# Splitting two interaction products into five parts in a recommendation tower, with new issue orders on three engines

## The edit

`interact` gets an optional part: part 0 does the waits and the first of the five products, the others one product each, and the last signals. Tiles 1 and 2 are issued so; tile 0 and tile 3 are issued whole. Beside this all three lists are put in another order from the start on, with other places for the small filling products (`keep_busy_*`, nine before and nine after). No computation is added or left out. The core of the diff:

```diff
@@ TensorE @@
-            def interact(i):
...
+            def interact(i, part=None):
+
+                if not part:
...
-                for c in range(WIDE):
+                for c in range(WIDE) if part is None else (part,):
                     mm = nc.tensor.matmul(o_bank(i)[:], z_qp[0:FILLED, i, c].rearrange("p j g -> p (j g)"),
                                           wl_sb[0:FILLED, c, :], start=(c == 0), stop=(c == WIDE - 1))
-                mm.then_inc(o_ready, 1)
+                if c == WIDE - 1:
+                    mm.then_inc(o_ready, 1)
...
```

More of the change, by code:

```diff
@@ L613, in _ @@
             nc.scalar.activation(warm_sb[:], eps_sb[:], ACT.Sqrt)
-            copy_ws()
             std_dense()
             take_dense_1(0)
-            take_dense_1(1)
+            copy_ws()
+            copy_gram()
             copy_emb(0)
[L619 to L622, removed]
             copy_emb(1)
             copy_emb(2)
+            std_u(0)
+            take_dense_1(1)
+            scale_dense()
+            take_dense_1(2)
+            take_dense_1(3)
+            copy_mix(0)
             std_u(1)
             square_bank(0)
-            std_bank(0)
-            take_dense_1(3)
-            scale_dense()
             copy_emb(3)
             std_u(2)
+            copy_mix(1)
+            std_bank(0)
+            square_bank(1)
             std_u(3)
-            copy_mix(1)
+            std_bank(1)
+            copy_emb(4)
+            copy_mix(2)
             scale_wl(0)
-            scale_wl(1)
[L636 to L641, removed]
-            scale_wl(2)
[L643 to L648, removed]
-            copy_emb(6)
[L650 to L655, removed]
+            square_bank(2)
+            std_u(4)
+            copy_z(0)
+            copy_mix(3)
+            std_bank(2)
+            copy_emb(5)
+            scale_wl(1)
+            copy_z(1)
+            square_bank(3)
+            std_bank(3)
+            copy_mix(4)
+            scale_wl(2)
+            copy_z(2)
+            std_u(5)
+            square_bank(4)
+            copy_emb(6)
+            copy_mix(5)
             std_bank(4)
@@ L658, in _ @@
             std_u(6)
-            copy_mix(5)
             copy_z(3)
+            scale_wl(3)
+            square_bank(5)
+            std_bank(5)
             std_u(7)
-            square_bank(5)
-            scale_wl(4)
-            std_bank(5)
+            copy_emb(8)
             copy_mix(6)
             copy_z(4)
-            copy_emb(8)
+            std_u(8)
             square_bank(6)
+            copy_mix(7)
             std_bank(6)
+            copy_emb(9)
             copy_z(5)
-            copy_mix(7)
@@ L672, in _ @@
-            std_u(8)
+            scale_wl(4)
             square_bank(7)
-            copy_emb(9)
+            std_bank(7)
+            copy_mix(8)
+            copy_z(6)
+            std_u(9)
+            copy_emb(10)
             std_out(0)
[L676 to L679, removed]
             copy_z(7)
-            copy_emb(10)
+            square_bank(8)
             copy_bank(8)
-            square_bank(8)
             copy_mix(9)
+            std_bank(8)
@@ L700, in _ @@
             copy_mix(11)
-            scale_z(1)
+            copy_z(9)
+            std_u(12)
             square_bank(11)
-            std_u(12)
             copy_bank(11)
-            copy_z(9)
-            std_bank(11)
+            std_out(1)
             copy_mix(12)
             copy_emb(13)
+            scale_z(1)
+            std_bank(11)
             copy_z(10)
+            std_u(13)
             square_bank(12)
             copy_bank(12)
-            relu_pair(0)
-            std_u(13)
@@ L1006, in add_dense_1 @@
                                         d1[:, :, P * i:P * i + P], ALU.add).then_inc(h1_added, 1)
-            centre_wsit()
             centre_ws()
             centre_wsi()
-            scale_ws()
+            clear_pads()
+            centre_wsit()
             dense_stats()
             place_wsi(0)
-            clear_pads()
             weigh_u(0)
+            place_wsi(1)
+            take_sc()
+            dense_norm()
             sum_u(0)
[L1017 to L1021, removed]
             split_bias()
             weigh_u(1)
+            scale_rows(0)
+            place_x(0)
             sum_u(1)
[L1025 to L1028, removed]
+            scale_ws()
+            sum_dense()
             weigh_u(2)
             sum_u(2)
+            scale_rows(1)
+            place_wsi(2)
             scale_rows(2)
-            place_wsi(3)
[L1033 to L1039, removed]
+            sum_bank(0)
+            norm_bank(0)
+            weigh_u(3)
+            sum_u(3)
+            place_x(1)
+            sum_bank(1)
+            norm_bank(1)
+            weigh_u(4)
+            place_wsi(3)
+            sum_u(4)
             scale_rows(3)
+            sum_bank(2)
             copy_z(0)
[L1042 to L1045, removed]
             norm_bank(2)
+            scale_rows(4)
+            weigh_u(5)
             copy_z(1)
-            weigh_u(5)
-            scale_rows(4)
-            sum_u(5)
             sum_bank(3)
             norm_bank(3)
+            sum_u(5)
             scale_rows(5)
+            take_sums()
+            sum_bank(4)
             weigh_u(6)
@@ L1056, in _ @@
             sum_u(6)
-            sum_bank(4)
-            place_x(2)
             norm_bank(4)
             weigh_u(7)
+            take_dense_sum()
+            copy_z(3)
+            sum_bank(5)
+            scale_rows(6)
             sum_u(7)
-            copy_z(3)
-            scale_rows(6)
-            sum_bank(5)
+            norm_bank(5)
             scale_rows(7)
-            norm_bank(5)
+            weigh_u(8)
+            sum_u(8)
             copy_z(4)
-            take_const()
[L1069 to L1074, removed]
-            count_out(0)
[L1076 to L1081, removed]
+            scale_rows(8)
+            place_x(2)
+            sum_bank(6)
+            copy_z(5)
+            norm_bank(6)
+            weigh_u(9)
+            take_const()
+            sum_u(9)
+            sum_bank(7)
+            norm_bank(7)
+            copy_z(6)
+            count_out(0)
             scale_rows(9)
             copy_z(7)
-            place_x(3)
+            norm_out(0)
             weigh_u(10)
+            sum_bank(8)
             sum_u(10)
-            sum_bank(8)
             scale_rows(10)
             norm_bank(8)
-            sum_bank(9)
             weigh_u(11)
@@ L1102, in _ @@
             sum_u(12)
+            copy_z(9)
             scale_rows(12)
+            count_out(1)
+            norm_out(1)
             sum_bank(11)
-            add_dense_pair(0)
-            norm_bank(11)
-            copy_z(10)
             weigh_u(13)
             sum_u(13)
+            norm_bank(11)
+            scale_rows(13)
+            copy_z(10)
+            add_dense_pair(0)
             sum_bank(12)
-            scale_rows(13)
+            place_x(3)
+            norm_bank(12)
             copy_z(11)
-            add_dense_pair(1)
             weigh_u(14)
             sum_u(14)
-            norm_bank(12)
             scale_rows(14)
             sum_bank(13)
+            add_dense_pair(1)
             weigh_u(15)
@@ L1121, in _ @@
             norm_bank(13)
+            sum_bank(14)
+            weigh_u(16)
+            scale_rows(15)
             copy_z(12)
-            scale_rows(15)
-            weigh_u(16)
             sum_u(16)
-            sum_bank(14)
+            scale_rows(16)
+            norm_bank(14)
             copy_z(13)
-            norm_bank(14)
-            scale_rows(16)
+            sum_bank(15)
+            sum_bank(16)
+            norm_bank(15)
+            copy_z(14)
+            norm_bank(16)
             count_out(2)
             norm_out(2)
[L1132 to L1136, removed]
             copy_z(15)
@@ L1425, in layer_3 @@
                 mm.then_inc(y_summed, 1)
-            sum_wsi()
+            project_dense()
+            turn_pairs(0)
             dense_1(0)
             turn_ws()
-            project_dense()
-            turn_pairs(0)
+            dense_1(1)
             sum_gram()
-            dense_1(1)
             embed(0)
+            turn_pairs(1)
+            sum_wsi()
+            embed(1)
             dense_1(2)
+            turn_pairs(2)
+            turn_dense()
+            dense_1(3)
             mix_bank(0)
-            turn_dense()
@@ L1453, in _ @@
-            keep_busy_u(4)
-            fold_const()
+            embed(4)
             project_bank(2)
+            keep_busy_t(5)
+            mix_bank(3)
+            turn_pairs(5)
             z_step(1)
[L1457 to L1461, removed]
             embed(5)
             project_bank(3)
-            keep_busy_t(6)
+            keep_busy_j(4)
             turn_pairs(6)
             mix_bank(4)
-            embed(6)
@@ L1468, in _ @@
             z_step(2)
             project_bank(4)
```

(70 more changed lines are left out.)

87 lines of the change are left out of this document (40 added, 47 removed).

## The program it belongs to

```python
e = stack([tbl_t[ids[:, t]] for t in range(26)], axis=1)     # 512 x 26 x 64
x = layer_norm(dense @ Wd.T, gd, bd)                         # 512 x 128
y = layer_norm(einsum('bnd,ed->bne', e, Ws), gs, bs)
y = layer_norm(einsum('bne,pn->bep', y, Wsi), gsi, bsi)      # over the 32 mixed items
T = concatenate([x[:, None, :], swapaxes(y, 1, 2)], axis=1)  # 512 x 33 x 128
Z = einsum('bnd,bmd->bnm', T, T)
z = layer_norm(Z[:, TRIL_I, TRIL_J] @ Wl.T, gl, bl)[:, :384]
h = relu(concatenate([z, dense], axis=1) @ W_top1 + b_top1)  # 512
h = relu(h @ W_top2 + b_top2)                                # 256
return h @ W_top3
```

## Baseline

| | |
|---|---|
| median of 3 runs | 178.25 us (178.07 to 178.46) |
| profiled execution | 178.26 us, span in the trace 176.4 us |
| TensorE matmuls (PE) | 146.4 us busy, 83% |
| VectorE (DVE) | 113.8 us busy, 65% |
| GpSimd (POOL), the gathers | 101.8 us busy, 58% |
| ScalarE (ACT) | 90.4 us busy, 51% |
| chain that ended last | 53% in the gathers, 18% issue, 18% PE |

### Its profile

The page is one execution under the profiler, slowest core; times in us unless marked ns, Lnnn a source line. Parts: engine busy times, 40 slices in busy tenths (PEclk is TensorE's granted clock), DMA queues, the critical chain, the costliest instruction groups (busy, mean ns, idle before and its releaser), DMA issues.

```text
span 176.4 us, 4513 instructions
## 1 busy us (share of the span) xinstructions
PE 146.4 (83%) x1777; PEld 95.8 (54%) x1777; DVE 113.8 (65%) x242; ACT 90.4 (51%) x188; POOL 101.8 (58%) x108
## 2 busy tenths in 40 slices
PE   0197662797998987979998989999999999686994
PEld 0054351245463856746647656478777665573683
DVE  1706797128556598897588798698758596931310
ACT  3003330244165837485647877479936984931142
POOL 2777777777777777777777777777777000000000
PEclk9999997559998799999999999999999999999999
DMA  5712554314333111113110231111111200021000
GB/s 165 303 30 55 137 120 80 96 46 135 88 89 84 33 25 33 31 43 85 29 30 22 51 81 33 23 26 24 33 26 41 63 4 0 4 48 31 0 0 0
DMA packets 6624, 9.92 MB, mean 56 GB/s; under 512 B 2659, under 2 KB 3379, under 8 KB 6502
## 3 DMA queue, kind: packets, MB, share of 16 engines
q1 hardware_dynamic: 3226, 6.16, 12.1%
q0 software_dynamic: 3328, 3.41, 8.8%
q10 hardware_dynamic: 50, 0.06, 0.2%
HBM read 8.32 MB, written 0.00 MB: 47 GB/s over the span
## 4 chain that ended last, share of the span: by engine, by line
POOL 53%; issue 18%; PE 18%; DMA 4%; DVE 3%; SPq 1%; ACT 1%; POOLq 1%; DVEq 0%
POOL emb L445 53%; PE ps_t L1308 3%; PE ps_m L1308 2%; PE ps_m L1393 2%; PE ps_j L1232 2%; PE ps_p L1258 2%; DMA z_qp<-z_rows 1%; DMA emb<-in_tables,row_index 1%; SPq L431 1%; DMA rows_sb<-in_rows_at 1%; PE ps_u L1217 1%; DVE z_rows L952 1%; PE ps_p L1352 1%; POOLq L124 1%; PE ps_z L1276 1%
## 5 line engine op out<-in xcount | busy, mean ns | idle before, releaser
L445 POOL DMA_INDIRECT emb<-in_tables,row_index x104 | 101.6, 976 | 34.2 <-issue 31.4
L920 DVE TENSOR_REDUCE p_var<-sq_p 128x32 f32<-128x1024 f32 (+1 forms) x17 | 19.6, 1154 | 8.6 <-ACT sq_p L499 8.3
L1232 PE MATMUL ps_j<-wsi_c,rows_n 128*128 128x192 f32 (+4 forms) x130 | 21.4, 307 | 2.4 <-DVE rows_n L910 2.4
L508 ACT ACTIVATE z_rows<-ps_z,consts_sb 32x264 f32<-32x264 f32 (+1 forms) x47 | 21.9, 466 | 2.4 <-PE ps_z L1276 1.9
L1232 PEld LDWEIGHTS ps_j<-wsi_c,rows_n 128*128 128x128 f32 x130 | 19.4, 190 | 6.4 <-DVE rows_n L910 4.8
L499 ACT ACTIVATE sq_p<-ps_p 128x1024 f32<-128x1024 f32 (+1 forms) x16 | 16.0, 1001 | 9.2 <-PE ps_p L1258 9.0
L1258 PE MATMUL ps_p<-mix,ws_g 64*128 64x512 f32 (+1 forms) x64 | 18.8, 666 | 0.0
L1217 PE MATMUL ps_u<-gram,emb_t 64*128 64x64 f32 x208 | 15.3, 280 | 3.7 <-ACT gram L458 1.5
L1217 PEld LDWEIGHTS ps_u<-gram,emb_t 64*128 64x128 f32 x208 | 13.3, 189 | 9.0 <-ACT emb_t L477 5.6
L890 DVE TENSOR_TENSOR prod<-ps_u,emb 128x384 f32<-128x384 f32 (+3 forms) x17 | 9.6, 564 | 9.3 <-PE ps_u L1217 9.0
L1276 PE MATMUL ps_z<-items 128*32 128x33 f32 x992 | 13.5, 202 | 2.1 <-ACT z_rows L508 1.1
(11 more groups left out here) (163 smaller groups left out, 199.4 us busy)
## 6 DMA issues: line engine op xcount, KB each, us to landing
emb<-in_tables,row_index POOLq DMA_INDIRECT x104, 2.5
w_sb<-in_w SPq DMA_DIRECT2D x3, 256.0 KB
consts_sb<-in_consts SPq DMA_DIRECT2D x1, 663.0 KB, 4.2
dense_wd<-in_dense SPq DMA_DIRECT2D x1, 640.0 KB, 5.3
w_sb<-in_w SPq DMA_DIRECT2D x1, 512.0 KB, 6.4
w_sb<-in_w SPq DMA_DIRECT2D x4, 128.0 KB
wl_sb<-in_wl_slots SPq DMA_DIRECT2D x1, 320.0 KB
z_qp<-z_rows SPq DMA_DIRECT2D x4, 80.0 KB
```

The lines of the kernel that those rows point to most:

```text
L445: pool.indirect_dma_start(out=emb[:, i, c, h, :], out_offset=None, in_=tables, in_offset=bass.IndirectOffsetOnAxis(ap=row_index[:, at:at + ...
L508: last = nc.scalar.activation(into, came, ACT.Copy, scale=rows_scale)
L920: nc.vector.tensor_reduce(p_var[:, s % 2, 0:HALF * n].rearrange("p (h s) -> p h s", h=HALF), sq_p[:, :, squares(s)].rearrange("p h (s q) - ...
L1232: mm = nc.tensor.matmul(out[:, o0:o0 + nb, :], rows_n[:, i % 2, c].rearrange("p h d -> p (h d)"), wsi_c[:, SPC * c + b0:SPC * c + b0 + nb, :],
```

## Expected

TensorE and the gathers were taken to bound the kernel together; last projection 2.0 us sooner, but last copies +0.5 us, plus 0.1 for ScalarE's scaling and waits: +0.6 us, 178.85 us, range 177.4 to 180.2.

## Measured

Run time went up by 1.7%.

The kernel after takes 181.26 us (180.72 to 182.19, 4 executions) where the kernel before takes 178.36 us (178.07 to 181.92, 4 executions): a ratio of 1.0174, 95% interval 1.0109 to 1.0239. Ratios leave out executions over 1.5% longer than the fastest of their kernel, as here the one of 181.92 us. A second measurement on another occasion gave 181.09 us and 1.012 (1.0088 to 1.0153). The profiled execution took 182.19 us, span 180.4 us, so 3.93 us more than the profiled one before (178.26 us). It is the longest of its four; the second profile, at 182.17 us, shows the same picture.

The account below looks back on a forecast made before the run.

Parts of the forecast that it names:

- The step that failed: TensorE at batch 14: the sum starts at the gather wait at 129.70 us; last projection ends at 148.4 instead of 150.4.
- the tail's own terms: From batch 14 to the last copy: 2.0 us saved before the last projection, then longer VectorE work; +0.5 us at the end.
- The work between batch 14 and the last projection: TensorE behind 129.70 us: 3.6 us of interaction and 1.3 of mixing leave, 2.9 of first layer enters; 2.0 us less.
- From the last projection to the last copy: VectorE's tail: parts 3.6 us, z step 0.8, normalisation 2.15, two copies 1.5; last copy ends at 156.4 us.
- ScalarE's scaling: Scaling of the turned output ahead of ScalarE's last three transfers; may add a few tenths of a us.
- The net of +0.5 us: End of VectorE's last two copies of z rows: 156.4 us against 155.9 before.
- The rival of the forecast: Gathers' last stretch: one landing 1.5 us sooner, or parts filling gaps, would carry through to 177.3 us; chance of faster 0.26.

## Looking back

### Why the prediction was wrong

The forecast was 178.85 us, 177.4 to 180.2, slower by 0.6 us. The kernel became slower, but by 2.3 to 2.9 us at the median, outside the range.

**The step that failed: TensorE was taken to be on time at batch 14.** The sum began at the wait for a gather at 129.70 us and let the last projection end 2.0 us sooner, at 148.4 us. The order of all calls ahead of this point was changed as well, and the sum put that at nothing. In the kernel after, batch 14's last transpose ends at 133.40 us instead of 130.00 and waits for nothing; the last projection ends at 151.79 us, 1.3 us later than before and not 2.0 sooner. The time is lost earlier still. With the embedding products of batch 11 and the z products of batch 8 done, both orders have made the same calls apart from filling products; that is at 107.31 us before and at 111.05 us after. So 3.74 of the 3.93 us between the two profiled executions lie ahead of this point. Behind it, parts and new tail included, TensorE needs 67.15 us before and 67.34 us after.

**The main cause: the new order has less cover for TensorE's waits ahead of batch 11, and in most profiles a low clock follows one of them; in both profiles of the kernel after it is the wait near 88 us, which the first tile's interaction covered before.** Before, this interaction (4.56 us) ran from 85.94 to 90.50 us, and TensorE came to the transposes of batch 9 at 91.81 us, 3.6 us after their last gather had landed (issued at 85.72 us, 2.5 us to landing). In the new order the interaction stands behind batch 9, and TensorE is there at 88.22 us. With the new lists up to batch 11 and the old ones from there, the gather, issued at 85.00 us, took 2.5 us and was in time; in the kernel after, issued at 85.48, it took 4.6 us and was not. TensorE idles 1.95 us for it and 0.57 us for ScalarE's copy, and then has its clock down to 0.50 (1.2 GHz) in 92 to 96 us and to 0.84 in 96 to 100. From batch 9's last transpose to the end of the interaction it is 10.77 us, where the same calls at full clock, in the execution with the gather in time, took 8.15 us: 2.6 us for the clock, 1.95 us for the gather. Two profiles of the kernel after, 182.19 and 182.17 us, show this alike.

It is not the only place. In two variants with the same calls up to batch 8 (one with filling products at batch 9, one with the old tail) TensorE did not wait for that gather, and was 2.12 and 3.89 us late at batch 14 all the same. There the clock fell to 0.57 from 68 to 72 us, behind 1.70 and 1.59 us of waiting for VectorE's items near 66 us. The kernel after waits 1.78 us at this place, with the clock at 1.00 behind it. In the kernel before no wait from 41 to 84 us is longer than 1.1 us. And in the one profile of the new lists in which the clock stayed at 1.00 from 40 to 150 us, with the old lists from batch 11 on, batch 14's last transpose ended at 129.48 us, 0.52 us earlier than before.

Moving the interaction alone behind batch 9 in the kernel before, with no part and with the old tail, makes it slower by 1.47% (1.0 to 1.9%), nearly all that the change cost (1.74%, and 1.2% in a second measurement). Its profile shows a third wait: 3.34 us for VectorE's items, with the clock at 0.59 from 88 to 92 us.

After 92 us there is little slack to make the time good: the waits of TensorE from 86 to 134 us, in the kernel after, are these (who waited for what, total us, times, longest):

```profile
PE ps_t L1204 <- DMA emb<-in_tables,row_index: 2.0, 1, 2.0
PE ps_p L1253 <- ACT mix L492: 0.7, 1, 0.7
PE ps_u L1217 <- ACT emb_t L477: 0.6, 1, 0.6
PE ps_m L1310 <- DMA z_qp<-z_rows: 0.3, 1, 0.3
PE ps_m L1333 <- DVE o_hat L966: 0.2, 1, 0.2
```

Behind 92 us that is 1.2 us of waits in 42 us. Work that was not done in the wait is pushed in front of everything after it. The Trainium skill states under "PSUM — Partial Sum Buffer", section "Engine vs sequencer instructions", that matmuls start and complete in program order; the trace agrees, as the interaction at 96.11 us starts only behind the batch 9 calls issued ahead of it.

**The clock has the larger share at batch 9, and whether filling products would win it back is not shown.** With four filling products ahead of batch 9's transposes and one behind them the kernel took 181.65 us, 2.1% over the kernel before. In the execution that was profiled the gather had moved all its packets by 88.6 us, before the fill began at 89.80, and the time had been lost near 68 us, so it doesn't show the clock without the wait or the wait without the clock. The Trainium skill states under "TensorE: Matmul & The Clock Gate", section "What's actually happening", that the gate knows two states only, 1.2 and 2.4 GHz; the trace agrees with 0.50 and 1.00 in whole stretches, and the values between are then stretches with both.

**The two steps that held: the tail's own terms.** The work between batch 14 and the last projection was to fall by 2.0 us; it fell by 2.09 us (18.39 against 20.48). From the last projection to the last copy it was to grow from 5.5 to 8.0 us; it grew from 5.44 to 8.22, as the output normalisation (2.16 us) waited for the other four parts. ScalarE's scaling, allowed a few tenths, added nothing: its last transfers began 0.08 us after the last copy. To the end of the list 2.62 us were lost. The net of +0.5 us is what was forecast for this end of the kernel. That the kernel became slower, as forecast, is luck for the most part: these 0.5 us were the reason given, and 3.40 of the 3.93 us came from elsewhere. Putting the old tail back into the kernel after gave 1.0132 where the kernel after had 1.012, which can't be told apart.

**The parts** of tile 1's interaction are not shown to cost anything by themselves: with the five products whole at the place of the first part the kernel took 182.54 us, against 181.09 us for the kernel after on the same chip.

**The rival of the forecast** for a faster kernel, a gather that lands sooner, was not what happened; the gather of batch 9 landed later, 4.6 and 3.7 us after its issue instead of 2.5. Late gathers are not new with the change: over all gathers of a profile whose landing is seen, the time to landing is 2.3 to 5.3 us before (median 2.5) and 2.3 to 5.1 us after (median 2.4). What differs is the work that stands in front of the call that needs the late one.

**What stays open.** The two profiles of the kernel after are the longest executions of their sets; the others, 180.4 to 181.8 us, were not profiled, and how much of their loss comes from a late gather, from the clock and from the place of the interaction is not shown. The new lists up to batch 11 followed by the old ones cost nothing that can be measured (0.9998, 0.995 to 1.0047; the median of all ten executions is 179.51 us against 179.21). So these lists can keep pace, and yet no execution of the kernel after came below 180.4 us, though its second half costs 0.2 us in the trace. The order of batches 11 to 13 may have a share: kept in its new form, with only what follows put back, it gave 1.0132 (1.0069 to 1.0194), clear of 0.9998, and took 24.09 us where the old order of the same calls took 22.42.

What makes a gather late was not tried either; the traces show a coincidence in time. In both profiles of the kernel after a load of instructions runs between 87 and 89 us, and there batch 9's last gather moves 30 packets where 32 are usual, and the next gather 34. In the kernel before the load runs between 86 and 87 us, and the 30 are those of the gather one earlier, which took 3.6 us to land and which TensorE needed only at 91.81 us.

### What to carry to other kernels

Where one engine has a fixed list and little slack, a long piece of work without near inputs is worth most at the place where the list would otherwise wait; before it is moved, look at the waits it covers now, in the timeline of that engine, and at those it will uncover at its new place. Look also at how much time there is between the landing of an input and the call that needs it: for batch 9's last gather 3.6 us before, and under 1 us in the new order where the gather was in time (issued at 85.00 us, 2.5 us to landing, transposes from 88.18 us). A sum that begins at a wait late in the kernel holds only if the engine still comes to that wait in time, so follow the engine through the part that was reordered ahead of it, to a point at which both orders have done the same calls. One profile names one way to lose the time; here variants with the same list up to batch 8 lost it at 68 us or at 92 us. A filling product takes the engine's time in an execution that has no wait to fill: four of them ran from 89.80 to 91.48 us, ahead of transposes whose last gather had moved all its packets by 88.6.

### What the runs showed of the hardware

After an idle time of 1.95 and 0.57 us with 0.30 us of work between, near 88 to 91 us, TensorE's granted clock was 0.50 in the whole of the next 4 us, though it was busy without a gap. The loss from that, 2.6 us, was larger than the wait that came before it. The same wait does not always have this effect: near 66 us, in kernels with the same order of calls up to there, 1.78 and 1.58 us of idle time left the clock at 1.00 from 68 to 72 us, while 1.70 and 1.59 us were followed by 0.57. One call order (the new lists up to batch 11, then the old) gave executions from 177.7 to 181.5 us. A gather of 128 rows that lands 2.5 us after its issue in one profile took 4.6 us in another: in the late case 30 packets were moved where 32 are usual, and 34 with the next gather, while a load of instructions ran (87 to 89 us). Whether the load holds them back is not shown.
